# A macaron block on eight cores: the opening of the attention batch by batch, merged third layers, and warm-up matmuls for TensorE

**Profiler page.** How to read it: one execution, slowest core, us unless ns; L and a number is a source line. 1 busy time by engine, 2 the same in 40 slices (tenths; PEclk the granted TensorE clock), 3 DMA queues, 4 the chain that set the end, 5 groups by cost and what they waited for, 6 DMA issues and landing times.

```text
span 555.6 us, 8409 instructions; the slowest of 8 cores (539.0 to 555.6 us)
## 1 busy us (share of the span) xinstructions
PE 432.4 (78%) x3333; PEld 167.9 (30%) x3333; DVE 476.5 (86%) x633; ACT 473.6 (85%) x381; POOL 38.4 (7%) x105
## 2 busy tenths in 40 slices
PE   6999867988778689677777986767676766668897
PEld 3544532332222224122222232222221211114543
DVE  3446549899999999999999999999999999997544
ACT  3434469999999899999999999999999999993533
POOL 7313400000000000000000000000000000002210
PEclk7555858999899999999999999999999999999855
DMA  6000000000000000000000000000000000000001
GB/s 152 2 0 1 1 0 1 1 2 0 2 1 1 0 1 2 1 0 2 1 1 0 1 1 1 1 2 1 0 1 1 1 0 2 1 1 1 2 1 38
DMA packets 1911, 3.18 MB, mean 6 GB/s; under 512 B 208, under 2 KB 1488, under 8 KB 1872
## 3 DMA queue, kind: packets, MB, share of 16 engines
q1 hardware_dynamic: 1872, 2.64, 1.8%
HBM read 2.11 MB, written 0.52 MB: 5 GB/s over the span
## 4 chain that ended last, share of the span: by engine, by line
ACT 38%; issue 14%; DVE 11%; PE 9%; ACTq 4%; POOL 1%; DVEq 0%
ACT ex L1069 38%; ACTq L1067 4%; PE psum L317 2%; PE psum L1183 2%; DVE ex L1299 2%; DVE frac L1292 1%; DVE peak L1241 1%; DVE ex L1288 1%; PE psum L334 1%; PE psum L298 1%; PE psum L325 1%; DVE turned L1313 1%; PE psum L343 1%; DVE st L1255 1%; DVE bits L1280 1%
## 5 line engine op out<-in xcount | busy, mean ns | idle before, releaser
L1069 ACT ACTIVATE ex<-st 128x2048 f32<-128x2048 f32 (+1 forms) x240 | 424.4, 1861 | 8.7 <-DVE st L673 5.0
L1183 PE MATMUL psum<-ex,v_now 128*32 128x512 f32 x2048 | 248.6, 608 | 93.4 <-ACT ex L1069 90.1
L1183 PEld LDWEIGHTS psum<-ex,v_now 128*32 128x32 f32 x2048 | 55.8, 110 | 239.8 <-ACT ex L1069 156.4
L1292 DVE SCALAR_TENSOR_TENSOR frac<-frac,bits 128x2048 f32<-128x2048 f32 x21 | 48.0, 2288 | 0.4
L1299 DVE SCALAR_TENSOR_TENSOR ex<-ex,frac 128x2048 f32<-128x2048 f32 x21 | 48.0, 2288 | 0.3
L1288 DVE SCALAR_TENSOR_TENSOR ex<-frac 128x2048 f32<-128x2048 f32 x21 | 47.5, 2260 | 0.1
L1313 DVE STREAM_TRANSPOSE turned<-psum 128x512 f32<-128x512 f32 x64 | 44.8, 705 | 2.8 <-PE psum L1183 1.5
L1241 DVE TENSOR_REDUCE peak<-psum 128x4 f32<-128x1024 f32 x28 | 33.3, 1215 | 1.9 <-PE psum L702 1.9
L1255 DVE COPY st<-psum 128x1024 f32<-128x1024 f32 x28 | 33.1, 1216 | 0.0
L225 POOL TENSOR_SCALAR ln_variance_c<-ln_moments_c 128x2 f32<-128x2 f32 x4 | 0.8, 193 | 441.1 <-DVE ln_moments_c L220 440.9
L424 ACT ACTIVATE h<-psum,params 128x256 f32<-128x256 f32 x24 | 11.4, 474 | 19.5 <-PE psum L317 19.5
(11 more groups left out here) (169 smaller groups left out, 458.0 us busy)
## 6 DMA issues: line engine op xcount, KB each, us to landing
groups<-in_groups_dram SPq DMA_DIRECT2D x1, 656.0 KB, 7.4
x<-in_x_dram SPq DMA_DIRECT2D x4, 128.0 KB, 4.5
out_dram<-x SPq DMA_DIRECT2D x4, 128.0 KB, 1.8
params<-in_params_dram SPq DMA_DIRECT2D x1, 322.0 KB, 7.7
ex<-in_early_dram SPq DMA_DIRECT2D x1, 256.0 KB, 6.2
params<-in_params_dram SPq DMA_DIRECT2D x1, 190.0 KB, 5.4
params<-in_params_dram SPq DMA_DIRECT2D x1, 128.5 KB, 3.8
```

The lines of the kernel that those rows point to most:

```text
L1069: ins = self.nc.scalar.activation(self.ex[:, slot, batches].rearrange("p b k q -> p (b k q)"), self.s.st[:, pair, c % HPP, batches].rearra ...
L1183: ins = self.nc.tensor.matmul(self.psum[STRIP * b:STRIP * (b + 1), bank, :], self.v_now[:, b, kc, h * HPP + jj, :], self.ex[:, slots[0]:sl ...
L1292: nc.vector.scalar_tensor_tensor(out=m, in0=m, scalar=QW, in1=power, op0=ALU.add, op1=ALU.mult).then_inc(self.pass_done, 1)
```

**Timings so far.**

| what | value |
|---|---|
| median of 3 runs | 559.01 us (556.93 to 559.27) |
| the profiled execution, its own time | 557.39 us |
| its span, slowest core (core 2) | 555.6 us |
| spans of cores 0 to 7 | 549.3, 539.0, 555.6, 545.0, 547.4, 547.2, 548.2, 539.5 us |
| mean granted TensorE clock, cores 0 to 7 | 0.938, 0.966, 0.904, 0.929, 0.926, 0.924, 0.919, 0.963 |
| busy on core 2 | TensorE 78%, VectorE 86%, ScalarE 85%, GpSimd 7% |
| exponentials (L1069) | 240, busy 424.4 us, mean 1861 ns |

**Reference program.**

```python
x = x + 0.5 * ffn(layernorm(x))     # first network
x = x + attention(layernorm(x))
x = x + 0.5 * ffn(layernorm(x))     # last network

def ffn(x):
    gf = global_net(x.mean(axis=1, keepdims=True))        # 128 -> 64 -> 32 -> 1
    out = x
    for _ in range(3):
        tf = sigmoid(gelu(gelu(gelu(out @ w1 + b1) @ w2 + b2) @ w3 + b3) @ w4 + b4)   # 128, 64, 32, 1
        combined = 0.7 * gf + 0.3 * tf
        out = out + (0.1 + adaptive_range * (combined - 0.5) * 2.0) * twist(out)
    return out

def attention(x):                    # 16 heads of 8, 256 positions
    for cpm, iw in zip(cos(phase_modulators), interference_weights):   # 16 channels
        scores = (Q * m) @ (K * m).T * SCALE              # m = cpm of the head
        scores = scores * cos(KERR * scores * scores)
        acc += softmax(scores) @ V * iw
    return (acc / 16) @ Wo + bo
```

**Modification.** The core of the diff. The first network now also puts three and one warm-ups into its steps 0 and 1, both networks put them ahead of layer 4 in steps 0, 1, 2, 6, 10 and 11, and the opening has them ahead of projections and scores. Layer 3 becomes one matmul a step. The opening works on one batch at a time, and the first six exponentials are taken in quarters. The last cell's products are done slot by slot. Some of the norm's small operations move from GpSimd to VectorE.

```diff
-WARM_START = 9
+WARM_START = 13
 
 
 class Guard:
...
         for t in range(k * ST, (k + 1) * ST):
             dve.wait_ge(self.stats_ready, t + 1)
             self.nc.vector.bn_aggr(self.moments[:, t, :], self.stats[:, t, :]).then_inc(self.moments_ready, 1)
+        t = slice(k * ST, (k + 1) * ST)
+        dve.wait_ge(self.moments_ready, (k + 1) * ST)
+        self.nc.vector.tensor_scalar(self.variance[:, t], self.moments[:, t, 1], LN_EPS, float(self.over ** 2), ALU.add,
+                                     ALU.mult).then_inc(self.variance_ready, 1)
 
     def roots(self, pool, k):
         t, nc = slice(k * ST, (k + 1) * ST), self.nc
         pool.wait_ge(self.moments_ready, (k + 1) * ST)
-        nc.gpsimd.tensor_scalar(self.variance[:, t], self.moments[:, t, 1], LN_EPS, float(self.over ** 2), ALU.add,
-                                ALU.mult).then_inc(self.root_step, 1)
         nc.gpsimd.tensor_scalar(self.minus_mean[:, t], self.moments[:, t, 0], -1.0, 0.0, ALU.mult,
                                 ALU.add).then_inc(self.root_step, 1)
-        pool.wait_ge(self.root_step, 2 * k + 2)
+        pool.wait_ge(self.root_step, k + 1)
+        pool.wait_ge(self.variance_ready, k + 1)
         nc.gpsimd.tensor_tensor(self.rstd[:, t], self.variance[:, t], self.s.minus_half[:], ALU.pow
                                 ).then_inc(self.rstd_ready, 1)
 
...
     L1, L2, L3, L4, CONTEXT, TURN = 0, 2, 3, 4, 5, 6
+    WARM_RAMP = (3, 1)
+
+    WARM = {0: 3, 1: 2, 2: 4, 6: 4, 10: 3, 11: 3}
 
...
         at = 2 * (2 * k + n)
-        self.nc.tensor.matmul(self.s.psum[0:to, self.CONTEXT, at:at + 2], col(self.s.params, w)[0:rows, :],
+        weights = col(self.s.params, w)[0:rows, :]
+        if k == 2:
+            weights = weights.to_broadcast([rows, to])
+        self.nc.tensor.matmul(self.s.psum[0:to, self.CONTEXT, at:at + 2], weights,
                               hidden[0:rows, 2 * n:2 * n + 2], start=True, stop=True).then_inc(self.g_mm, 1)
 
     def layer1(self, pe, t):
...
-        for c in range(ST):
-            ins = self.nc.tensor.matmul(self.s.psum[STRIP * c:STRIP * (c + 1), self.L3, 0:P],
-                                        col(self.s.params, "w3", c * STRIP, STRIP), self.s.h2[:, u % 2, :],
-                                        start=True, stop=True)
-        ins.then_inc(self.l3_ready, 1)
+
+        self.nc.tensor.matmul(self.s.psum[0:ST * STRIP, self.L3, 0:P], col(self.s.params, "w3"), self.s.h2[:, u % 2, :],
+                              start=True, stop=True).then_inc(self.l3_ready, 1)
 
     def layer4(self, pe, u):
-        pe.wait_ge(self.h3_ready, u + 1)
         if u:
             pe.wait_ge(self.tanh_ready, u)
+
+        keep_warm(self.nc, self.s, self.s.psum[:, self.L4, :], self.WARM.get(u, 0))
+        pe.wait_ge(self.h3_ready, u + 1)
         self.nc.tensor.matmul(self.s.psum[:, self.L4, 0:2 * ST], self.s.h3[:, u % 2, :], self.s.w4[:],
                               start=True, stop=True).then_inc(self.l4_ready, 1)
 
...
+            if t == 8 and guard:
+                guard.spread(pe)
+            if guard and t < len(self.WARM_RAMP):
+                keep_warm(self.nc, self.s, self.s.psum[:, self.L4, :], self.WARM_RAMP[t])
...
-    def scalar(self, act):
+    def scalar(self, act, exp_call=None):
         nc, s, p = self.nc, self.s, self.s.params
         self.put(act, 0, True)
         for t in range(STEPS + 2):
...
                 act.wait_ge(self.l3_ready, u + 1)
                 nc.scalar.activation(s.h3[0:ST * STRIP, u % 2, :], s.psum[0:ST * STRIP, self.L3, 0:P], ACT.Gelu,
                                      bias=col(p, "b3")[0:ST * STRIP, :]).then_inc(self.h3_ready, 1)
+            if t == STEPS + 1 and exp_call is not None:
+
+                nc.scalar.activation(exp_call, s.minus_half[:, 0:1], ACT.Exp)
             if 1 <= t <= STEPS:
                 u = t - 1
                 act.wait_ge(self.l2_ready, u + 1)
...
-    def vector(self, dve, guard=None, next_norm=None):
+    def vector(self, dve, guard=None, next_norm=None, opening=None):
         dve.wait_ge(self.s.consts_ready, 3)
         for u in range(STEPS):
             k = u % CHUNKS
...
                 next_norm.statistics(dve, k)
                 if k:
                     next_norm.normalise_vector(dve, k - 1)
+                if k == 1:
+                    guard.factors(dve)
         if next_norm:
+            opening.split_parts(dve, 0)
             next_norm.normalise_vector(dve, CHUNKS - 1)
 
 
...
 class Opening:
 
 
-    NATURAL = (0, 6, 2, 4)
-    SCORES = (6, 0, 0, 2)
-    TURNED = (0, 2)
-    VALUES = 4
+
+    PROJECTED = (0, 2, 4, 0)
+    SCORES = (6, 2, 4, 0)
+    VALUES = 6
 
     def __init__(self, nc, ctx, s, ffn, next_norm):
         def sem(name):
...
-    def half(self, x, f):
-        return x[:, f * BPH:(f + 1) * BPH, :].rearrange("p b q -> p (b q)")
-
-
-
-    def project(self, pe, f):
-        pe.wait_ge(self.ffn.ft_ready, STEPS + (f + 1) * CHUNKS // HALVES)
+
+
+    def project(self, pe, b):
+        pe.wait_ge(self.ffn.ft_ready, STEPS + b + 1)
+        if b == 2:
+
+            pe.wait_ge(self.factors_ready, 1)
+        if b == 3:
+            pe.wait_ge(self.peak_ready, 1)
         for n, at in enumerate((GK, GQ)):
-            self.nc.tensor.matmul(self.psum[:, 2 * f + n, :], self.s.group(0, at, P),
-                                  self.s.ft[:, f * BANK:(f + 1) * BANK],
-                                  start=True, stop=True).then_inc(self.projected, 1)
-
-    def values(self, pe, f):
-        for t in range(f * TILES // HALVES, (f + 1) * TILES // HALVES):
+            self.nc.tensor.matmul(self.psum[:, self.PROJECTED[b] + n, 0:SEQ], self.s.group(0, at, P),
+                                  self.s.ft[:, b * SEQ:(b + 1) * SEQ], start=True, stop=True).then_inc(self.projected, 1)
+
+    def values(self, pe):
+        pe.wait_ge(self.st_kept, 1)
+        for t in range(TILES):
             ins = self.nc.tensor.matmul(self.psum[:, self.VALUES, t * STRIP:(t + 1) * STRIP],
                                         self.s.ft[:, t * P:(t + 1) * P], self.s.group(0, GV, STRIP),
                                         start=(t == 0), stop=(t == TILES - 1), skip_group_check=True)
         ins.then_inc(self.valued, 1)
 
     def natural_scores(self, pe, b):
-        pe.wait_ge(self.split, 2 * (b // BPH + 1))
-        if b == 1:
+        pe.wait_ge(self.split, 2 * b + 2)
+        keep_warm(self.nc, self.s, self.psum[:, self.PROJECTED[b], :], 1)
+        natural_scores(self.nc, self.s, self.pair(self.PROJECTED[b]), 0, b).then_inc(self.natural, 1)
+
+    def turn_maxima(self, pe, b):
+        pe.wait_ge(self.max_kept, b + 1)
+        for t in range(2):
+            ins = self.nc.tensor.transpose(self.psum[:, self.PROJECTED[b], t * P:(t + 1) * P],
+                                           self.s.peak[:, b, t, :], col(self.s.params, "ident"))
+        ins.then_inc(self.turned, 1)
+
+    def scores(self, pe, b):
+        if b == 0:
+            pe.wait_ge(self.rows_set, 1 + HPG)
             pe.wait_ge(self.ffn.ft_ready, STEPS + CHUNKS)
-        if b == 3:
-            pe.wait_ge(self.kept_values, 1)
-        keep_warm(self.nc, self.s, self.psum[:, self.NATURAL[b], :], 1)
-        natural_scores(self.nc, self.s, self.pair(self.NATURAL[b]), 0, b).then_inc(self.natural, 1)
-
-    def turn_maxima(self, pe, f):
-        pe.wait_ge(self.max_kept, BPH * (f + 1))
-        for t in range(4):
-            ins = self.nc.tensor.transpose(self.psum[:, self.TURNED[f], t * P:(t + 1) * P],
-                                           self.s.peak[:, f * BPH + t // 2, t % 2, :], col(self.s.params, "ident"))
-        ins.then_inc(self.turned, 1)
-
-    def scores(self, pe, b):
-        pe.wait_ge(self.peak_ready, b // BPH + 1)
-        if b == 2:
-            pe.wait_ge(self.st_kept, 2)
+        pe.wait_ge(self.peak_ready, b + 1)
         keep_warm(self.nc, self.s, self.psum[:, self.SCORES[b], :], 1)
         turned_scores(self.nc, self.s, self.pair(self.SCORES[b]), 0, b).then_inc(self.scored, 1)
 
-    def tensor(self, pe, guard):
+    def tensor(self, pe):
         ffn = self.ffn
-        guard.spread(pe)
         ffn.turn(pe, STEPS)
+        pe.wait_ge(self.s.groups_loaded, 16)
+        keep_warm(self.nc, self.s, self.psum[:, 0, :], 2)
+        self.project(pe, 0)
         ffn.turn(pe, STEPS + 1)
-        pe.wait_ge(self.s.groups_loaded, 16)
-        self.project(pe, 0)
+        keep_warm(self.nc, self.s, self.psum[:, 2, :], 1)
+        self.project(pe, 1)
         ffn.turn(pe, STEPS + 2)
+        pe.wait_ge(ffn.tanh_ready, STEPS)
+        keep_warm(self.nc, self.s, self.psum[:, 4, :], 4)
+        self.natural_scores(pe, 0)
+        self.project(pe, 2)
         ffn.turn(pe, STEPS + 3)
-        self.values(pe, 0)
-        self.natural_scores(pe, 0)
+        self.turn_maxima(pe, 0)
         self.natural_scores(pe, 1)
-        self.project(pe, 1)
-        self.values(pe, 1)
-        self.turn_maxima(pe, 0)
```

(170 more changed lines are left out.)

**Estimate beforehand.** TensorE and its clock were taken to set the networks' pace, ScalarE the exponentials between. Gains of 9, 7 and 9 us cut the 555.6 us span to 530.6; about 2 us launch and some 2 us reserve made 534 us, range 521 to 549.

**Effect.** Change in run time: -3.7%.

The median fell from 559.14 us to 537.52 us (4 runs each: 556.93 to 559.30 and 535.83 to 540.68); the ratio is 0.963, 95% interval 0.957 to 0.969. Spans after, cores 0 to 7: 538.9, 538.7, 537.8, 535.3, 531.7, 534.1, 533.4, 534.3 us. In the profiled run of the changed kernel (540.68 us, one of four) the granted clock of cores 0 to 3 stood at 0.81 for long stretches, so I read this kernel on cores 4 to 7 unless I say otherwise.

A forecast was written before the change was run, and what follows sets the result against it.

The forecast's parts named there:

- the opening's 7 us: Opening: working batch by batch starts exponentials earlier and mostly closes ScalarE's 5.04 us idle time, 7 us net gain.
- the merged layers' share: Both networks: one layer-3 matmul less a step saves 0.29 us at low clock, 0.17 at high, 2 to 3 us a network.
- the clock's share of the first network: First network: TensorE's clock rises, saving 11 us of a possible 17.5, since the ramp needs some steps.
- the price of the warm-ups: Networks: 23 warm-ups in the first, 19 in the last, 0.40 us each, half falling into waits; 4 us a network.
- First network: forecast 9 us: First network: 11 us from the clock plus 2 from merged layers minus 4 for warm-ups, 9 us gained.
- a possible 17.5: First network: twelve steps at 1.46 us less each would be 17.5 us, if every step ran at the high clock.
- the first quarter starts some 6 us earlier and the idle time mostly closes: Opening: batch by batch, the first quartered exponential starts some 6 us earlier and ScalarE's 5.04 us idle mostly closes.
- the 3 us that I had put: Opening: 24 short exponentials on ScalarE cost about 3 us more, leaving 7 us net gain.
- Last network: forecast 9 us: Last network: 11 us from the clock plus 2 from merged layers minus 4 for warm-ups, 9 us gained.
- The clock's 11 us: Last network: TensorE at the high clock saves 11 us, as core 1 showed before.
- The reserve of 2 us for a core that misses the clock: Whole kernel: some 2 us added because one of eight cores will probably miss the clock in some stretch.
- The way to be slower: Networks: clock stays at 0.50, 42 warm-ups add 30 us against 7 and 7 gained, 575 us; chance of slower 0.06.

**Why the prediction was right, and where it was wrong.**

The forecast was 534 us, 521 to 549, from 25 us less of span; measured were 537.5 us, 21.6 us less. The way and the main cause were right. Of the terms, the opening's 7 us and the merged layers' share were absent, and the clock's share of the first network and the price of the warm-ups were mis-sized. In what follows `ft` is the transposed result of the first network, the input of the opening, and an undisturbed core is one of cores 4 to 7 of the changed kernel's profiled run, where cores 0 to 3 showed a clock of 0.81.

**The cause: the clock of TensorE in the two networks.** The kernel before with nothing but the warm-ups added took 537.9 us; the changed kernel with the networks' warm-ups taken out, and everything else kept, took 558.1 us, against 559 before. That is the whole effect, from both sides. Before, every core had at least one network at 0.50 or the greater part of the first: a step took 3.40 us there and 1.95 after, 41.7 to 54.2 us to the end of the first network against 39.8 to 41.0, and 52.0 to 53.8 us against 42.5 in the last one on five cores of eight. Which of the added warm-ups (four more at the start, four in the first two steps, 19 ahead of layer 4) are needed for it was not separated.

**First network: forecast 9 us, measured 13.2.** I had taken 11 us of clock of a possible 17.5, because the clock would have to rise over some steps. It did not have to: before, the low clock comes in the network's first steps (layer 1 takes 1.20 us and more from 8.0 to 10.6 us on, on seven cores), and with the warm-ups it does not fall at all. On the slowest core the first `ft` of the opening came at 54.2 us before and at 41.0 us after on the latest undisturbed core. I had also left the four more warm-ups at the start out of the count: 27 were added here, not 23.

**Merged third layers: forecast 2 to 3 us a network, measured nothing.** I had counted one matmul less a step as half of the two's time, 0.29 us. Two matmuls of 32 output partitions took 0.58 us at the low clock and the merged one 0.62; with the merge added to the warm-ups alone, the first network's end and the last network's length stayed the same (39.8 to 40.5 and 43.6 to 43.7 us). The Trainium skill's page "TensorEngine Tiling (Array Packing)", "Tiling Modes", says that different tiles can work in parallel; had I applied it, the term would have been zero.

**The opening: forecast 7 us, measured nothing on the slowest core and 1.5 to 3 on three others.** The step that failed is "the first quarter starts some 6 us earlier and the idle time mostly closes". The first exponential did start 4.8 us earlier after `ft` (12.0 against 16.8 us), and the shorter exponentials cost less than the 3 us that I had put (24 quarters took 12.9 us, the ten halves and one whole before about 11.5). But what counts is when all four batches' scores are there, and the last batch's come 28.0 us after `ft`, against 27.9 us in the old opening behind a network at full clock (the kernel with warm-ups alone, core 1: 68.11 - 40.16); over all cores it is 26.0 to 28.2 us against 25.4 to 29.6. The batches go one after the other through maxima, transposes, a copy and scores, with TensorE at 0.50 from about 55 us. So the one idle stretch of 5.0 us became four, 8.3 us in all. From `ft` to the last exponential it is 449.4 us before on the slowest core and four more, 452.3 on the other three, and 449.3 to 450.8 after. With 18 more warm-ups in the opening the clock stayed up on seven cores and the next stage began 5.3 us earlier, but then ScalarE waited 5.2 us for products that stood behind VectorE's maxima, and the kernel took 535.6 us: at most 1.8 us of 5.3 came through, and the times of the two kernels do not tell them apart. So the opening's gain was held back by the clock and the chain of batches, and behind that, as far as that trace shows, by VectorE.

**Last network: forecast 9 us, measured 9.5** on a core without the disturbance (52.0 to 42.5). The clock's 11 us was right: before, a core at the high clock took 41.0 us and the slowest one 52.0. The other parts were off in opposite ways: the merge gave nothing, and the warm-ups cost 2.4 us and not 4 (42.5 us with them, 40.1 without, at the high clock). They are still right there: with the warm-ups in the first network alone, seven cores ended at 531.1 to 532.4 us and one lost the clock, took 50.0 us, and ended at 538.8; the median of that kernel's times was 543.7. About 1 us is gained there that neither merge nor warm-ups explain (43.6 us in the kernel with warm-ups alone, 42.5 after); the norm's variance on VectorE and the slot-by-slot last products are left as causes, and this was not separated.

**The sum, and the luck in it.** On the slowest core of before and the slowest undisturbed one of after, the three terms are 13.2, -1.4 and 9.5 us, 21.3 in all, where 9, 7 and 9 were forecast. That 534 us came within 3.5 us of 537.5 is in part luck: the first network gave 4 us more than I had counted, and made up for half of what the opening lacked. The reserve of 2 us for a core that misses the clock was not needed, since in the profiled run none fell to 0.50 in a network. What I had not counted with is a clock of 0.81: the slowest core of the profiled run lost 5.3 us to it in the last network (47.8 against 42.5), and that run took 540.7 us, the other three 535.8 to 537.6.

**The way to be slower** did not come: it needed the clock to stay at 0.50 with the warm-ups, and all eight cores held 1.00 in the first network.

**What to carry to other kernels.**

A chain of small f32 matmuls can have TensorE without idle time in the profile and still run at half its clock; compare the same step on a fast and a slow core, and ask in which few microseconds the clock was lost. Here 27 dummy matmuls in the first network and 19 in the last, at the start and in six of the twelve steps, kept it for the whole stage. Where the slowest of eight cores is the metric, such matmuls may cost every core 2.4 us and still pay, if they spare one core 7.5. Before you split a stage so that it starts earlier, look at when its last piece arrives, and at the next engine in line: an earlier start alone moved nothing on the slowest core here.

**What the runs showed of the hardware.**

**Half clock with a busy engine.** On core 2 before, TensorE had no idle time before its matmuls from 25 to 45 us, and the granted clock was 0.50, the lower of its levels (1.2 of 2.4 GHz), to the end of the network. The Trainium skill, "TensorE: Matmul & The Clock Gate", section "Why this matters for your kernels", advises to leave no long idle gaps between bursts of matmuls, so that throughput does not drop. In these rows TensorE had no gap at all, and the clock stayed low all the same.

**A third level, by the die.** On cores 0 to 3 the clock was 0.81 for long stretches, on cores 2 and 3 from before 100 us to beyond 350 us and on cores 0 and 1 from between 300 and 350 us to the end, while cores 4 to 7 stayed at 1.00 from 200 to 530 us (windows of TensorE in the changed kernel, core 2 and core 4):

```profile
200.00:250.00 50.00, 45.78 (x372) 0.81 0.01 1
...
200.00:250.00 50.00, 37.45 (x344) 1.00 0.00 1
```

The Trainium skill's page "TensorE: Matmul & The Clock Gate", in "Seeing it yourself", tells of a current limiter that takes a whole die to 13/16 of the clock. By that figure it would be 0.8125, and the 0.81 agrees; that the cores of one die entered it at different moments, two at a time, is in these traces. Among the exponentials it cost cores 0 and 1 nothing: from `ft` to the last one they took 450.6 and 450.9 us, as the undisturbed ones (449.3 to 450.8). Cores 2 and 3, at 0.81 in an earlier and longer part, took 454.6 and 453.0 us. In the last network it cost cores 0 and 1 5 us (47.8 and 47.7 against 42.5).

**The clock column can be wrong.** On core 1 before it says 1.00 from the start to 40 us, but layer 1 takes 1.20 us or more in each of its first six steps, from 8.03 us on; it starts at 23.22 and 26.64 us, a step of 3.42 us, the low clock's pace. At 31.63 it takes 0.68 us, the fast form (timeline of TensorE):

```profile
23.22 1.22 PE L317 MATMUL psum<-ft,params 128*128 128x256 f32 x2
...
26.64 1.20 PE L317 MATMUL psum<-ft,params 128*128 128x256 f32 x2
...
31.63 0.68 PE L317 MATMUL psum<-ft,params 128*128 128x256 f32 x2
```

The duration of one known matmul (1.20 or 0.68 us) is the surer clock.
